# A fused transformer kernel on one core: the last chunk's turn, totals, transposes and third output projection, each one step later

## The edit

The turn of the last chunk's maxima moves from behind the last maximum's scores in step 108 to step 109, behind a weighing. The totals of the first three quads of the last chunk move from steps 118, 122 and 126 to 119, 123 and 127. The two transposes move from steps 119 and 121 to 120 and 122, and the third output projection from step 124 to 125. VectorE's part of the transposes and of the projection is bound to the same lists and moves with them. `REDUCES` is 474, `WIDE` 38, `NB` 4, `NC` 8, `QUADS` 32 and `STEPS` 128, so `LAST_TURN` is 109.

```diff
+        LAST_TURN = (REDUCES - 1 - WIDE) // NB + 1
...
         def step_of_total(u):
-            return 4 * u + 7 if u < QUADS - 4 else 4 * u + 6
+            return 4 * u + 7
...
-        OUT_STEPS, TURN_STEPS = (STEPS - 17, STEPS - 16, STEPS - 4), (STEPS - 9, STEPS - 7)
+        OUT_STEPS, TURN_STEPS = (STEPS - 17, STEPS - 16, STEPS - 3), (STEPS - 8, STEPS - 6)
...
                 last.then_inc(s_sm, 1)
-                if turned_after(m) is not None:
+                if turned_after(m) is not None and m < REDUCES - 1:
                     turn(turned_after(m))
...
                 if step >= 2:
                     weigh(step - 2)
+                if step == LAST_TURN:
+                    turn(NC - 1)
                 for u in range(QUADS - 1):
                     if step_of_total(u) == step:
                         total(u)
```

## What the kernel has to compute

```python
x = x + _L0_attn_a_ref(_layernorm(x), ...)
x = x + _L0_ffn_ref(_layernorm(x), ...)
x = x + _L0_attn_b_ref(_layernorm(x), ...)   # 8 heads of 32, rank 64
x = x + _L0_ffn_ref(_layernorm(x), ...)

# in _L0_attn_b_ref
scores = jnp.einsum('bqhd,bkhd->bhqk', q, k) * scale
attn = jax.nn.softmax(scores, axis=-1)
out = jnp.einsum('bhqk,bkhd->bqhd', attn, v)
return out.reshape(b, t, N_HEADS * HEAD_DIM) @ Wo.T
# in _L0_ffn_ref, for each of two experts
inter = jax.nn.relu(h @ wi_w.T + (h @ A.T) @ Bm.T)
out = out + top_k_values[k] * (inter @ wo_w.T)
```

## Baseline

| | |
|---|---|
| time, median of 3 runs | 548.48 us (547.05 to 548.54) |
| the profiled execution | 546.83 us, span 545.0 us |
| TensorE busy | 516.6 us (95%) |
| VectorE busy | 433.8 us (80%) |
| ScalarE busy | 365.5 us (67%) |
| GpSimd busy | 400.1 us (73%) |
| chain that ended last | TensorE 68%, VectorE 17%, ScalarE 4%, DMA 4% |

### Its profile

One profiled execution on the slowest core, in us unless ns is written; L12 is line 12 of the kernel. 1 busy time (PEld: TensorE's weight loads), 2 busy tenths in 40 slices (PEclk: granted clock), 3 DMA queues, 4 the chain that ended last, 5 costly groups with the idle time before them and its releaser, 6 DMA issues.

```text
span 545.0 us, 16206 instructions
## 1 busy us (share of the span) xinstructions
PE 516.6 (95%) x6826; PEld 269.1 (49%) x6826; DVE 433.8 (80%) x783; ACT 365.5 (67%) x700; POOL 400.1 (73%) x197
## 2 busy tenths in 40 slices
PE   7889987879999999999999999999999999989997
PEld 7656642343444554554455345445545535334665
DVE  5567688999888878888887888888888872998753
ACT  4566634538777767777776777777677767886453
POOL 3105439905999999999999999999999999750110
PEclk9999999999999999999999999999999999999999
DMA  7000213740000022004001300400130040040011
GB/s 194 3 0 2 52 42 95 186 92 2 4 2 4 3 9 17 3 3 23 5 2 6 21 4 3 22 4 3 9 19 3 3 23 3 2 21 1 2 40 38
DMA packets 20794, 13.23 MB, mean 24 GB/s; under 512 B 10002, under 2 KB 18450, under 8 KB 20722
## 3 DMA queue, kind: packets, MB, share of 16 engines
q1 hardware_dynamic: 17826, 8.53, 12.6%
q0 software_dynamic: 1504, 2.82, 2.2%
q10 hardware_dynamic: 1392, 0.85, 0.6%
HBM read 2.59 MB, written 1.05 MB: 7 GB/s over the span
## 4 chain that ended last, share of the span: by engine, by line
PE 68%; DVE 17%; ACT 4%; DMA 4%; SPq 3%; issue 2%; POOL 1%; ACTq 0%; DVEq 0%
PE ps L1087 31%; PE ps L1180 17%; DVE mpart L824 5%; DVE mpart L822 5%; PE ps L998 5%; PE ps L1197 4%; PE ps L1014 4%; PE ps L1201 3%; PE ps L1216 1%; SPq L344 1%; DMA orec<-orow 1%; PE ps L1023 1%; DMA orow<-rsum 1%; DVE stats L648 1%; ACT prob L587 1%
## 5 line engine op out<-in xcount | busy, mean ns | idle before, releaser
L824 DVE TENSOR_REDUCE mpart<-ps 128x1 f32<-128x512 f32 (+1 forms) x442 | 277.5, 691 | 47.2 <-PE ps L1087 39.5
L587 ACT ACTIVATE prob<-ps 128x512 f32<-128x512 f32 x512 | 266.8, 608 | 55.5 <-PE ps L1087 54.5
L453 POOL TENSOR_TENSOR bsum<-bsum,prob 128x1696 f32<-128x1696 f32 x56 | 213.4, 3811 | 8.0
L1087 PE MATMUL ps<-Qs,Ks 98*32 98x512 f16 x2048 | 178.6, 379 | 0.5 <-ACT V L574 0.2
L1087 PE MATMUL ps<-Ks,Qs 96*32 96x512 f16 x1744 | 158.6, 379 | 1.7 <-DVE mpart L824 1.0
L1180 PE MATMUL ps<-prob,V 128*32 128x512 f32 x1024 | 134.2, 592 | 1.0 <-ACT wide L592 0.6
L449 POOL TENSOR_TENSOR bsum<-prob 128x1696 f32<-128x1696 f32 x28 | 106.7, 3812 | 19.0 <-ACT prob L587 19.0
L1087 PEld LDWEIGHTS ps<-Qs,Ks 98*32 98x32 f16 x2048 | 61.1, 96 | 63.2 <-ACT prob L587 33.6
L409 POOL TENSOR_SCALAR wide<-x,rstd,shift 128x128 f32<-128x128 f32 x40 | 32.1, 812 | 81.4 <-DVE shift L685 81.4
L1087 PEld LDWEIGHTS ps<-Ks,Qs 96*32 96x32 f16 x1744 | 51.3, 95 | 72.8 <-DVE mpart L824 31.9
L1180 PEld LDWEIGHTS ps<-prob,V 128*32 128x32 f32 x1024 | 33.9, 110 | 25.7 <-issue 2.6
(11 more groups left out here) (121 smaller groups left out, 392.5 us busy)
## 6 DMA issues: line engine op xcount, KB each, us to landing
rcol<-osum SPq DMA_DIRECT2D x112, 2.0 KB, 1.8
orec<-orow SPq DMA_DIRECT2D x28, 64.0 KB, 5.7
x<-x_in SPq DMA_DIRECT2D x4, 256.0 KB, 5.5
Ks<-prob SPq DMA_DIRECT2D x32, 32.0 KB, 1.9
Ks<-prob POOLq DMA_DIRECT2D x6, 128.0 KB, 4.4
Ks<-prob SPq DMA_DIRECT2D x6, 128.0 KB, 4.4
Qs<-prob SPq DMA_DIRECT2D x6, 128.0 KB, 4.8
Qs<-prob POOLq DMA_DIRECT2D x6, 128.0 KB, 4.3
```

Of the source, the lines that this page charges most:

```text
L453: gp.tensor_tensor(total, total, gp_part(prob[:, s0 + n, :]), ALU.add).then_inc(s_add, 1)
L587: act.activation(prob[:, step % NP, j * BK:(j + 1) * BK], ps[:, ring_of_score(e), :], ACT.Exp, scale=SCALE).then_inc(s_p, 1)
L824: dve.reduce_max(mpart[:, col, j:j + 1], src.rearrange("p a b -> p (a b)"), axis=AX).then_inc(s_maxed, 1)
L1087: last = mm(ps[j * HD:(j + 1) * HD, bank, :], rows[:, j * HD:(j + 1) * HD], columns, start=True, stop=True)
```

## Forecast, written ahead of the run

TensorE and ScalarE were taken to set the pace together, with VectorE the limit behind the third projection. Gains of 1.2, 1.3 and some 0.5 us made 3.0 us: 545.5 us, range 543.6 to 548.2.

## Measured

Run time went down by 0.51%.

| | before | after |
|---|---|---|
| time, median | 547.28 us (546.75 to 548.54, 8 runs) | 544.9 us (543.07 to 546.27, 8 runs) |
| ratio to before | | 0.9949, 95% interval 0.9935 to 0.9963 |
| the profiled execution, and its span | 546.83 and 545.0 us | 543.64 and 541.8 us |
| TensorE busy | 516.6 us (95%) | 517.6 us (96%) |
| VectorE busy | 433.8 us | 434.8 us |

The ratio stands for 2.8 us (547.28 x 0.0051), between 2.0 and 3.6 us by its interval. Four of the eight executions after the change had a mean granted TensorE clock of 0.997 and took 545.33 to 546.27 us; the other four, at 1.000, took 543.07 to 544.47 us. The busy times hardly change: the same work has less waiting between it.

What follows compares the result with a forecast made beforehand.

Steps and rivals of the forecast that it cites:

- The turn's wait goes in full, and the whole tail inherits 1.2 us: At the turn, TensorE's 1.21 us wait vanishes, covered by two scores and a weighing; everything after gains about 1.2 us.
- The total's 0.69 us goes: At a total, TensorE's 0.69 us wait vanishes because one step later VectorE's sum is ready.
- The transposes wait about a microsecond, covered by the four tiles that ScalarE has in hand: At the second transposes, TensorE still waits about a microsecond for GpSimd, within the four score tiles ScalarE has in hand.
- TensorE waits 2 to 3 us at the projection: At the third projection, TensorE arrives sooner and waits some 2 to 3 us for GpSimd's division.
- The division only shifts by the turn's 1.2 us: GpSimd's division before the third projection hangs on a DMA and comes earlier only by the turn's 1.2 us.
- One step less is left behind the projection, 2.06 us: After the third projection, TensorE has one step less left, 2.06 us.
- VectorE becomes the limit and takes back part of it, so that 1.3 us is left: Behind the projection, VectorE's statistics, three 2.29 us sums and small work run to 502.2, against 503.52 before: 1.3 us gained.
- Some 0.5 us because ScalarE is no longer late at the start of the feed-forward: At the start of the feed-forward, ScalarE is no longer late, which gives some 0.5 us.
- The way to a slower kernel: VectorE's projection part delays last total and feed-forward about 2.5 us against the turn's 1.2: 549.8 us; slower had chance 0.08.

## Afterwards

### Why the prediction held, though several of its steps failed

The forecast was 545.5 us, 3.0 us faster than the 548.48 us of three runs; with eight runs the kernel before took 547.28 us, and 544.9 us was measured after the change, 2.8 us faster by the ratio.

The main cause of the 2.8 us: one more step of the attention, some 2 us of work, now runs in time in which TensorE used to wait. Before, it waited 0.69 us at the first total of the last chunk and 1.35 us at the second transposes, 2.04 us in all, for sums and rows that VectorE and GpSimd finish at moments of their own. With totals, transposes and projection moved and the turn left where it was, the ratio was 0.9949, the same as with everything moved; in that trace the step stood in place of these waits (0.28 us left). Behind the third projection two steps remain and not three: from its start to the feed-forward 8.42 us and not 10.38.

The other 0.83 us lies in front of the projection, which waits for GpSimd's division. In all eight traces the division ends 3.41 to 3.49 us after VectorE has started a pair of its block sums, and moving the transposes lets VectorE start that pair 0.9 us sooner after them, as it no longer waits 0.99 us for them. That reading rests on traces; no run changed the pair alone.

The two halves need each other. Between the end of GpSimd's normalisation, which the transposes need, and the end of the division, which the projection needs, lie 7.9 us before and 7.1 after, and three steps fill them. With totals and transposes moved alone only two steps lie between, and TensorE waited 2.01 us; with the projection moved alone there are four, and it came 1.06 us after the division. The traces gain some 0.9 and 0.8 us that way, counted from the second transposes, against 2.8 together. The times agree but don't prove it: the projection alone gave 0.9981, totals and transposes alone 0.9991, the turn alone 0.9999, which sum to 1.6 us with intervals of 0.7 to 1.0 us to either side of each, and the executions whose TensorE clock was lowered for a while differ in number from kernel to kernel.

Point by point:

- "The turn's wait goes in full, and the whole tail inherits 1.2 us": the first half was right (1.28 us at the first projection), the second is the step that failed. The turn moved alone gave 0.9999, and its trace from a common mark in step 107 to the end is 103.28 us long against 103.34. VectorE's variance came earlier and was held by GpSimd's last sum: one instruction of 8 columns grew from 1.48 to 2.84 us and ended 0.03 us after GpSimd. From VectorE's first block sum to the second transposes nothing of the gain is left (+0.09 and -0.01 us). With that sum taken off GpSimd, the instruction took 0.17 us and the turn was worth 0.9 us (543.15 against 544.08).
- "The total's 0.69 us goes": right. The total started within 0.10 us of the matmuls ahead of it, at the same moment as before and with one more step done.
- "The transposes wait about a microsecond, covered by the four tiles that ScalarE has in hand": the wait was right, 1.25 us. The cover was not: ScalarE stood for 1.21 us.
- "TensorE waits 2 to 3 us at the projection": failed, it was 0.15 us. TensorE doesn't come to the projection sooner, since the transposes didn't move in time and three steps lie between the two as before.
- "The division only shifts by the turn's 1.2 us": the size came near for another reason. Of the 1.24 us between the two records 0.40 were there ahead of the change; the other 0.84 us is VectorE's pair of block sums, as told above, and came without the turn too.
- "One step less is left behind the projection, 2.06 us": right, 1.96 us.
- "VectorE becomes the limit and takes back part of it, so that 1.3 us is left": failed. Its last sum ended at 500.84 us, near the 501.0 that the forecast comes to (502.2 less 1.2), but it then waited 0.26 us for ScalarE, so it took nothing back.
- "Some 0.5 us because ScalarE is no longer late at the start of the feed-forward": near. TensorE used to wait 0.35 us for ScalarE's last exponentials there and now doesn't; this is part of the 1.96 us.

So the sum came out by luck in part. It had 1.2 us in front of the projection and 1.8 us (1.3 and 0.5) behind it; 0.83 and 1.96 us were measured. The first term had the wrong cause, the turn; the second counted on a limit by VectorE that TensorE didn't meet.

The way to a slower kernel, VectorE's part of the projection in front of the last sums, didn't come about: the last total started 3.19 us earlier than before (503.35 against 506.54 us), and so did the feed-forward.

### What to carry to other kernels

Before you credit a removed wait to the end of the kernel, follow it to the next thing that has its own clock: here a GpSimd sum 13 us later swallowed 1.28 us. Where two pieces of work are each held by a result from another engine, what counts is how much independent work stands in front of each and between them; move them together, and test the parts alone and all but one, since their gains need not add. Look at the granted clock of every execution before you compare medians: here an execution in which it was lowered took 1.5 to 1.8 us longer, which is more than any of the parts is worth by its ratio. A short instruction that suddenly takes microseconds is a wait in disguise: compare its end with the ends on the other engines.

### What the runs showed of the hardware

- VectorE and GpSimd hold each other up in both directions. Held by GpSimd, VectorE's addition of 8 columns from SBUF took up to 2.84 us, and 0.17 when GpSimd was done. The other way, GpSimd's division of 128x512 took 1.28 to 1.89 us and ended 3.41 to 3.49 us after VectorE had started a pair of block sums, in all eight traces. And GpSimd's normalisation of a 128x128 tile takes 453 ns in the median of the kernel after the change, but 2472 ns in the median of the eight that run beside VectorE's block sums. The view by line of these instructions, over all of the kernel after the change and then from 463 to 484 us (duration in ns: shortest, median, longest):

```profile
L412 POOL TENSOR_SCALAR wide<-x,rstd,shift x40: 438/453/2553, 43.5 to 520.7; 128x128 f32<-128x128 f32 x40
```

```profile
L412 POOL TENSOR_SCALAR wide<-x,rstd,shift x8: 447/2472/2553, 466.9 to 482.1; 128x128 f32<-128x128 f32 x8
```

This is what holds the second transposes at their moment: 15.69 us for eight tiles.

- TensorE's clock fell after a short pause. With totals and transposes moved alone, TensorE stood for 2.01 us at the projection, and about a microsecond after it had started again its granted clock went to half, 1.2 GHz. The view by stretches of that run (length, busy time by engine, then granted clock, DMA share and GB/s):

```profile
core 0: us, PE busy (x) PEld busy (x) DVE busy (x) ACT busy (x) POOL busy (x), PEclk, DMA share, GB/s
...
490.00:491.00 1.00, 0.79 (x7) 0.82 (x8) 1.00 (x1) 0.00 (x0) 0.06 (x1) 1.00 0.00 0
491.00:492.00 1.00, 1.00 (x8) 1.00 (x8) 1.00 (x1) 0.00 (x0) 0.00 (x0) 0.61 0.08 16
492.00:493.00 1.00, 1.00 (x9) 0.78 (x12) 0.21 (x1) 0.00 (x0) 0.00 (x0) 0.50 0.00 0
493.00:494.00 1.00, 1.00 (x13) 0.47 (x16) 0.89 (x2) 0.28 (x1) 0.00 (x0) 0.50 0.00 0
494.00:496.00 2.00, 2.00 (x32) 0.57 (x24) 0.68 (x4) 1.29 (x3) 0.00 (x0) 0.84 0.00 0
```

The projection took 2.83 us instead of 2.02. With the turn moved alone TensorE stood for 1.89 us at the total, and the granted clock stayed at 1.00. With everything but the turn moved it was 0.50 from 85 to 87 us, after TensorE had stood for 1.35 us at some transposes and 0.24 us a little later; in the trace of the kernel before the same two waits left it at 1.00. So the same pause did and did not lower the clock.

- The lowered clock shows in the time. Executions with a mean granted clock of 0.997 or less took 1.5 us more than the others in the kernel before (548.68 against 547.13 us in the median, on the first chip) and 1.8 us more in the kernel after (545.54 against 543.78). It was so in 8 of 30 executions of the kernel before and in 4 of 11 on another chip, in 4 of 8 of the kernel after, in 4 of 7 of everything but the turn, in 10 of 12 of the turn alone, in 3 and 4 of 12 of the projection alone and of totals and transposes alone, and in 1 of 12 of the two kernels with GpSimd's last sum gone. What makes it more frequent was not tested.
